# Top-k rows by an index table instead of a packed copy, in a graph and expert network on one core

**Profile.** One profiled execution on the slowest core, in us unless ns is written; L12 is line 12 of the kernel. 1 busy time (PEld: TensorE's weight loads), 2 busy tenths in 40 slices (PEclk: granted clock), 3 DMA queues, 4 the chain that ended last, 5 costly groups with the idle time before them and its releaser, 6 DMA issues. The chain is left out here.

```text
span 4975.4 us, 52368 instructions
## 1 busy us (share of the span) xinstructions
PE 3378.1 (68%) x14533; PEld 2488.0 (50%) x14533; DVE 2863.2 (58%) x8193; ACT 1589.7 (32%) x3687; POOL 2036.6 (41%) x2037
## 2 busy tenths in 40 slices
PE   6866756649989997777679859776710000079998
PEld 5655535526656665444368748665600000046665
DVE  7889858841231222999679967587869972000010
ACT  2278823321231121677534313233310000022222
POOL 0076647777710000777576300275334404711111
PEclk9977768869999999899889979899955555589999
DMA  7889877751233122788677547688858854821111
GB/s 247 283 312 319 272 195 260 246 159 39 67 109 99 60 60 79 262 279 280 213 214 235 172 165 244 213 304 278 283 211 281 281 196 151 306 73 63 51 58 46
DMA packets 316873, 953.55 MB, mean 192 GB/s; under 512 B 69589, under 2 KB 116922, under 8 KB 303682
## 3 DMA queue, kind: packets, MB, share of 16 engines
q1 hardware_dynamic: 210930, 701.22, 40.8%
q0 software_dynamic: 100208, 222.99, 15.4%
q10 hardware_dynamic: 5472, 26.15, 1.3%
HBM read 495.24 MB, written 486.42 MB: 197 GB/s over the span
## 5 line engine op out<-in xcount | busy, mean ns | idle before, releaser
L1691 PE MATMUL m_py<-m_w,m_ht 128*112 128x256 f32 x1856 | 405.4, 379 | 0.0
L1675 PE MATMUL m_ph<-m_xt,m_w 128*128 128x448 f32 x928 | 367.8, 556 | 35.6 <-ACT m_xt L1724 28.3
L977 POOL DMA_INDIRECT e_msg<-t_z,k_lane_i x235 | 244.7, 1041 | 335.9 <-POOLq L90 227.6
L2059 POOL DMA_INDIRECT d_yg<-t_y,k_from x160 | 157.4, 983 | 502.6 <-POOLq L90 454.1
L1691 PEld LDWEIGHTS m_py<-m_w,m_ht 128*112 128x112 f32 x1856 | 326.3, 177 | 69.7
L2526 PE MATMUL s_pc<-s_cnt,k_ones 128*128 128x1 f32 x66 | 19.4, 363 | 474.2 <-DVE s_cnt L2553 401.3
L1729 ACT ACTIVATE m_ht<-m_ph,m_b 128x448 f32<-128x448 f32 x224 | 133.1, 634 | 642.1 <-PE m_ph L1675 418.3
L1959 DVE TENSOR_TENSOR m_yt<-m_py,m_b 128x1024 f32<-128x1024 f32 x20 | 24.5, 1224 | 524.4 <-PE m_py L1891 524.4
L1748 DVE TENSOR_SCALAR m_ht<-m_ph,m_b 128x448 f32<-128x448 f32 x224 | 145.5, 679 | 296.1 <-PE m_ph L1675 294.4
L1098 POOL DMA_INDIRECT e_msg<-t_hp,k_src_pos x235 | 241.8, 1029 | 143.1 <-DVE e_run L1220 78.8
L1863 POOL DMA_INDIRECT out<-m_yt,m_io x80 | 77.9, 973 | 512.4 <-DVE m_io L1963 494.1
(11 more groups left out here) (406 smaller groups left out, 8884.7 us busy)
## 6 DMA issues: line engine op xcount, KB each, us to landing
t_sums<-e_run SPq DMA_DIRECT2D x94, 660.0 KB, 3.7
t_sel<-g_row SPq DMA_DIRECT2D x40, 1028.0 KB
s_rows<-t_sel SPq DMA_DIRECT2D x40, 1028.0 KB, 8.2
f_s<-t_sums SPq DMA_DIRECT2D x47, 660.0 KB
t_hp<-f_hp SPq DMA_DIRECT2D x47, 645.0 KB, 3.1
t_sums<-e_run SPq DMA_DIRECT2D x47, 645.0 KB, 6.0
t_slots<-h_blank ACTq DMA_DIRECT2D x38, 672.0 KB
m_xe<-t_slots SPq DMA_DIRECT2D x56, 448.0 KB, 5.2
```

The lines of the kernel that those rows point to most:

```text
L977: pool.indirect_dma_start(msg[:, i % NM, :], None, table, bass.IndirectOffsetOnAxis(ap=C["lane_i"][:, i, 0:1], axis=0)).then_inc(g_in[i % ...
L1675: i = pe.matmul(ph[f % 2][:, 0:NW], w1[:, k, c_, f * P:(f + 1) * P], xt[:, c_, :], start=(c_ == 0), stop=(c_ == KC - 1))
L1691: i = pe.matmul(py[b][0:R, j, :], ht[:, b, f, j * R:(j + 1) * R], w2[:, k, f, :], start=(f == 0), stop=(f == FC - 1))
L2059: pool.indirect_dma_start(yg_t[:, g % NY, j, :], None, T["y"], bass.IndirectOffsetOnAxis(ap=C["from"][:, g * J + j:g * J + j + 1], axis=0))\
```

**Timings so far.**

| | before |
|---|---|
| time, median of 3 | 4972.87 us (4971.35 to 4983.88) |
| profiled execution | 4977.23 us |
| its span | 4975.4 us |
| mean granted TensorE clock | 0.849 |
| PE / DVE / ACT / POOL busy | 3378.1 / 2863.2 / 1589.7 / 2036.6 us |
| `select_rows`: first instruction, last scatter issued | at 4056.64 us, at 4364.56 us |
| `two_layers`: first load issued | at 4372.59 us |

**Task.**

```python
def _L1_ffn_ref(x, attention_mask, wr, br, w1, b1, w2, b2):   # x: (1, 20000, 256), w1: (256, 1024)
    b, s, d = x.shape
    weights = (jnp.einsum('bsd,do->bso', x, wr) + br)[..., 0]
    k = max(1, int(CAPACITY * s))                              # CAPACITY = 0.5
    kk = k - 1 if k > 1 else 1
    _, idx = jax.lax.top_k(weights, k)
    sel_idx = idx[:, :kk]
    sel = jnp.take_along_axis(x, sel_idx[:, :, None], axis=1)
    h = jax.nn.gelu(jnp.einsum('bkd,dh->bkh', sel, w1) + b1)
    y = jnp.einsum('bkh,hd->bkd', h, w2) + b2
    w_sel = jnp.take_along_axis(weights, sel_idx, axis=1)
    y = y * w_sel[..., None]
    processed = jnp.zeros_like(x).at[batch_idx, sel_idx].set(y)
    return processed + x
...
x = x + _L1_ffn_ref(_layernorm(x, axis=-1)[None], ...)[0]
```

**Patch.** Three things change together. The threshold is found in 11 turns, one of a single bit and ten of three bits: each turn counts the rows for up to seven candidates at once. Instead of scattering the rows to `packed`, the stage builds a table of row numbers by place: one-hot tiles for the place's partition and column are multiplied on TensorE and summed in PSUM over all 40 groups, and the table stays in SBUF. The new `chosen_layers` gathers each block's rows from `sel` by that table with indirect transfers of GpSimd, four blocks ahead, and scatters the results by the same table; its loops are written out, the first layer of block n + 1 stands before the second layer of block n, and its weights are loaded from SyncE. `two_layers` and `packed` are gone, and `sel` loses the column of row numbers. In the diff most of the removed lines are left out; they stand in the kernel above.

```diff
--- before.py
+++ after.py
...
-SW = 2 * D + 2
+SW = 2 * D + 1
+SCOLS = SB * J
+DIGITS = (30, *range(27, -1, -3))
...
-                v.tensor_copy(row[:, :, 2 * D + 1].bitcast(I32), cols(C["ids"], g))
...
-def select_rows(nc, T, C):
+def choose_rows(nc, T, C):
...
+        hot_p = sb(c, nc, "s_hot_p", [P, NB, J, P])
+        hot_c = sb(c, nc, "s_hot_c", [P, NB, J, SCOLS])
...
+            sp.dma_start(steps_i[:, :, :], T["c_steps_i"]).then_inc(S["par"], 16)
+            sp.dma_start(steps_f[:, :, :], T["c_steps_f"]).then_inc(S["par"], 16)
         @block.tensor
         def _(pe):
...
+            for n in range(STEPS + 2):
+                w = 7 if 2 <= n <= STEPS else 1
                 pe.wait_ge(S["cnt"], n + 1)
...
+                pe.matmul(pc[:, 0:w], C["ones"][:, :], cnt[:, 0:w], start=True, stop=True).then_inc(S["tot"], 1)
+            pe.wait_ge(S["cnt"], STEPS + 3)
             pe.matmul(pp[:, 0:G], C["tri"][:, :], egs[:, :], start=True, stop=True)
             pe.matmul(pp[:, 256:256 + G], C["ones"][:, :], egs[:, :], start=True, stop=True).then_inc(S["tot"], 1)
...
+            pe.wait_ge(S["cnt"], STEPS + 4)
+            pe.matmul(pc[:, 0:1], C["tri"][:, :], cnt[:, 0:1], start=True, stop=True).then_inc(S["tot"], 1)
+            for g in range(G):
+                pe.wait_ge(S["hot"], g + 1)
+                for j in range(J):
+                    i = pe.matmul(pid[:, 0:SCOLS], hot_p[:, g % NB, j, :], hot_c[:, g % NB, j, :], start=(g == 0 and j == 0),
+                                  stop=(g == G - 1 and j == J - 1), skip_group_check=True)
+                i.then_inc(S["sum"], 1)
...
+            step.then(v.tensor_scalar(junk[:, 0, :], valid[:, :], 1.0, 3.0e38, ALU.subtract, ALU.mult))
+            step.then(v.tensor_tensor(u_t[:, :], u_t[:, :], junk[:, 0, :], ALU.add))
+            v.wait_ge(S["par"], 32)
+            for n, shift in enumerate(DIGITS):
+                k = min(7, (1 << (31 - shift)) - 1)
+                step.then(v.tensor_tensor(cand[:, 0:k], thr[:, 0:1].to_broadcast([P, k]), steps_i[:, n, 0:k], ALU.bitwise_or))
+                for a in range(k):
+                    i = v.scalar_tensor_tensor(junk[:, a, :], u_t[:, :], cand[:, a:a + 1].bitcast(F32), one[:, :], ALU.is_ge, ALU.mult,
+                                               accum_out=cnt[:, a:a + 1])
+                i.then_inc(S["cnt"], 1)
                 v.wait_ge(S["tot"], n + 2)
...
+                step.then(v.scalar_tensor_tensor(hits[:, 0:k], pc[:, 0:k], want[:, 0:1], steps_f[:, n, 0:k], ALU.is_ge, ALU.mult,
+                                                 accum_out=digit[:, 0:1]))
+                step.then(v.tensor_copy(add[:, :], digit[:, :]))
+                step.then(v.tensor_tensor(thr[:, :], thr[:, :], add[:, :], ALU.bitwise_or))
...
+            step.then(v.tensor_tensor(at_i[:, 0, :], pre[:, :], junk[:, 0, :], ALU.add))
+            v.tensor_scalar(at_i[:, 1, :], at_i[:, 0, :], P - 1, None, ALU.bitwise_and)
+            step.then(v.tensor_scalar(at_i[:, 2, :], at_i[:, 0, :], 7, (1 << 20) - 1, ALU.arith_shift_right, ALU.bitwise_and))
+            step.then(v.tensor_copy(at[:, :, :], at_i[:, 1:3, :]))
+            for g in range(G):
+                after(v, S["sum"], g - NB + 1)
+                v.tensor_tensor(hot_p[:, g % NB], C["iota"][:, 0:P].unsqueeze(1).to_broadcast([P, J, P]),
+                                at[:, 0, g * J:g * J + J].unsqueeze(2).to_broadcast([P, J, P]), ALU.is_equal)
+                for j in range(J):
+                    n = g * J + j
+                    i = v.tensor_scalar(hot_c[:, g % NB, j, :], C["iota"][:, 0:SCOLS], at[:, 1, n:n + 1], idf[:, n:n + 1],
+                                        ALU.is_equal, ALU.mult)
+                i.then_inc(S["hot"], 1)
+            v.wait_ge(S["sum"], G)
+            v.tensor_scalar(C["row_i"][:, 0, :], pid[:, 0:SCOLS], -1.0, 0.0, ALU.add, ALU.max)
+            step.then(v.tensor_scalar(free[:, :], pid[:, 0:SCOLS], 0.0, FAR, ALU.is_equal, ALU.mult))
+            step.then(v.scalar_tensor_tensor(C["row_i"][:, 1, :], pid[:, 0:SCOLS], -1.0, free[:, :], ALU.add, ALU.add))
+
+
+
+def chosen_layers(nc, T, C):
+
+
+    FC, NX = FF // P, 4
+    with Stage(nc) as c:
+        xe = sb(c, nc, "n_xe", [P, NX, J, SW])
+        w1 = sb(c, nc, "n_w1", [P, KC, FF])
+        w2 = sb(c, nc, "n_w2", [P, FC, D])
+        b1 = sb(c, nc, "n_b1", [P, FC])
+        b2 = sb(c, nc, "n_b2", [P, D])
+        xt = sb(c, nc, "n_xt", [P, KC, GROUP])
+        ht = sb(c, nc, "n_ht", [P, 2, FC, GROUP])
+        yt = sb(c, nc, "n_yt", [P, 2, J, D])
+        pxt = ps(c, nc, "n_pxt", [P, KC, 512])
+        ph = [ps(c, nc, f"n_ph{n}", [P, 512]) for n in range(2)]
+        py = [ps(c, nc, f"n_py{b}", [P, J, D]) for b in range(2)]
+        x_in = [sem(c, nc, f"n_x_in{b}") for b in range(NX)]
+        y_out = [sem(c, nc, f"n_y_out{b}") for b in range(2)]
+        names = ("par", "pt", "xt", "h", "ht", "y", "yt", "step")
+        S = {n: sem(c, nc, "n_s_" + n) for n in names}
+        block = c.enter_context(nc.Block())
+
+        @block.sync
+        def _(sp):
+            for out, in_ in ((w1[:, :, :], T["ffn_w1"][0].rearrange("(c p) f -> p c f", p=P)), (b1[:, :], T["ffn_b1"][0]),
+                             (w2[:, :, :], T["ffn_w2"][0].rearrange("(c p) d -> p c d", p=P)),
+                             (b2[:, :], T["ffn_b2"][0].partition_broadcast(P))):
+                sp.dma_start(out, in_).then_inc(S["par"], 16)
+
+        @block.gpsimd
+        def _(pool):
+            top = pool.to_reg(NP - 1)
+
+            def gather(n):
+                after(pool, S["yt"], n - NX + 1)
+                for j in range(J):
+                    a = n * J + j
+                    pool.indirect_dma_start(xe[:, n % NX, j, :], None, T["sel"],
+                                            bass.IndirectOffsetOnAxis(ap=C["row_i"][:, 0, a:a + 1], axis=0)).then_inc(x_in[n % NX], 16)
+
+            def scatter(n):
+                pool.wait_ge(S["yt"], n + 1)
+                for j in range(J):
+                    a = n * J + j
+                    pool.indirect_dma_start(T["out"], bass.IndirectOffsetOnAxis(ap=C["row_i"][:, 1, a:a + 1], axis=0),
+                                            yt[:, n % 2, j, :], None, bounds_check=top, oob_is_err=False).then_inc(y_out[n % 2], 16)
+
+            for n in range(NX):
+                gather(n)
+            for n in range(SB):
+                scatter(n)
+                if n + NX < SB:
+                    gather(n + NX)
+            for b in range(2):
+                pool.wait_ge(y_out[b], 16 * J * (SB // 2))
+
+        @block.tensor
+        def _(pe):
+            def turn(n):
+                pe.wait_ge(x_in[n % NX], 16 * J * (n // NX) + 16 * J)
+                after(pe, S["xt"], n)
+                for k in range(KC):
+                    for j in range(J):
+                        i = pe.transpose(pxt[:, k, j * P:(j + 1) * P], xe[:, n % NX, j, k * P:(k + 1) * P], C["ident"][:, :])
+                i.then_inc(S["pt"], 1)
+
+            def first(n):
+                pe.wait_ge(S["xt"], n + 1)
+                for f in range(FC):
+                    after(pe, S["ht"], n * FC + f - 1)
+                    for k in range(KC):
+                        i = pe.matmul(ph[f % 2][:, :], w1[:, k, f * P:(f + 1) * P], xt[:, k, :], start=(k == 0), stop=(k == KC - 1))
+                    i.then_inc(S["h"], 1)
+
+            def second(n):
+                after(pe, S["yt"], n - 1)
+                for j in range(J):
+                    for f in range(FC):
+                        if j == 0:
+                            pe.wait_ge(S["ht"], n * FC + f + 1)
+                        i = pe.matmul(py[n % 2][:, j, :], ht[:, n % 2, f, j * P:(j + 1) * P], w2[:, f, :], start=(f == 0),
+                                      stop=(f == FC - 1))
+                i.then_inc(S["y"], 1)
+
+            turn(0)
+            pe.wait_ge(S["par"], 64)
+            first(0)
+            turn(1)
+            for n in range(SB):
+                if n + 1 < SB:
+                    first(n + 1)
+                if n + 2 < SB:
+                    turn(n + 2)
+                second(n)
+
+        @block.scalar
+        def _(act):
+            act.wait_ge(S["par"], 64)
+            for n in range(SB):
+                act.wait_ge(S["pt"], n + 1)
+                after(act, S["h"], n * FC)
+                act.copy(xt[:, :, :], pxt[:, :, :]).then_inc(S["xt"], 1)
+                after(act, S["y"], n - 1)
+                for f in range(FC):
+                    act.wait_ge(S["h"], n * FC + f + 1)
+                    act.activation(ht[:, n % 2, f, :], ph[f % 2][:, :], ACT.Gelu_apprx_tanh, bias=b1[:, f:f + 1]).then_inc(S["ht"], 1)
+
+        @block.vector
+        def _(v):
+            step = Steps(v, S["step"])
+            v.wait_ge(S["par"], 64)
+            for n in range(SB):
+                y, x = yt[:, n % 2], xe[:, n % NX]
+                v.wait_ge(S["y"], n + 1)
```

(183 more changed lines are left out.)

6 lines of the change are left out of this document (2 added, 4 removed).

**Outcome.** The kernel now needs 3.7% less time.

| | before | after |
|---|---|---|
| time, median | 4976.32 us (4971.35 to 4983.88, 4 runs) | 4793.85 us (4779.54 to 4803.6, 4 runs) |
| ratio, 95% interval | | 0.963 (0.9602 to 0.9658) |
| profiled execution, its span | 4977.23, 4975.4 us | 4779.54, 4777.6 us |
| mean granted TensorE clock | 0.849 | 0.865 |
| PE / DVE / POOL busy | 3378.1 / 2863.2 / 2036.6 us | 3426.2 / 2903.3 / 1958.8 us |

A forecast was written before the change was run, and what follows sets the result against it. The search was taken as alternating VectorE and a tiny matmul, the packing as GpSimd-bound, the last layers as TensorE-bound. Packing -207, search -44, table +69 and copy -4 summed to -186 us: 4788 us expected, range 4762 to 4825 us.

The forecast's parts named there:

- The search: In the threshold search: a three-bit digit costs an estimated 4.1 us, 43 us in all instead of 87.7 us, so -44 us.
- What bounded the packing: In the packing: GpSimd is the limit, issuing a scatter each 1.28 us (0.97 busy, 0.30 between), 215 us in all.
- Gathers are free beside TensorE: In the last layers: eight indirect transfers take GpSimd 10.2 us a block, far under TensorE's 28 us, so nothing changes.
- the way to end slower that was named: In the last layers: gathers landing over 9.5 us a block late give back 190 us, about 4980 us; chance of slower 0.02.
- The table: New VectorE work: 1.45 to 1.85 us a group, 66 us for 40, plus 3 us of steps, +69 us; TensorE hidden behind.
- The upper end of the range: In the table of places: TensorE at its half clock is the limit, and the kernel takes 4825 us.
- The closing of the stage: Between the packing and the last layers: the closing of 8.0 us (4364.56 to 4372.59) stays after the change.
- The packing term: In the choosing stage: removing the 215 us packing but keeping the closing of 8.0 us gives -207 us.
- The second update: In the second update, ahead of the choosing: the dropped copy may give 4 us.

**Why the prediction was right in the whole, and where its steps missed.**

**The main cause.** The kernel became faster by 3.7% (4976.32 to 4793.85 us, ratio 0.963 with the interval 0.9602 to 0.9658) because 160 scatters that GpSimd issued one after the other, while TensorE and VectorE stood idle, left the path. They and the stage's closing took 215.0 us of the trace. The gathers and the table of row numbers that took their place put 71.9 us on the path. With the old search kept, this exchange alone made the kernel 140 us faster (4977.62 to 4837.43 us, ratio 0.972). The search of three bits a turn gives the rest: put alone into the old kernel it made it 53 us faster (4984.76 to 4931.6 us, ratio 0.9895), and the two ratios multiplied are 0.962.

**What bounded the packing: as forecast.** GpSimd was named as the limit, with 1.28 us a scatter (0.97 busy, 0.30 between). The DMA engines were busy for 0.86 of that stretch, at 299 GB/s, so traffic was a near rival. The groups of the kernel before, the packing's scatters and those of the last layers (busy us, mean ns, idle before):

```profile
L2516 POOL DMA_INDIRECT t_packed<-s_rows,s_io x160 | 155.7, 973 | 200.9 <-ACT s_io L2539 150.3 <-issue 43.1 <-DMA s_rows<-t_sel 7.4
...
L1863 POOL DMA_INDIRECT out<-m_yt,m_io x80 | 77.9, 973 | 512.4 <-DVE m_io L1963 494.1 <-issue 18.3
```

A scatter holds GpSimd for 973 ns in both, though in the last layers the DMA share is only 0.15 (4400 to 4700 us). So its price did not follow the load of the DMA engines. Traffic entered in a small way, through the loads of the rows: GpSimd waited 7.4 us for them. With only the search changed that wait was 1.5 us, and the packing with its closing 212.1 instead of 215.0 us. The Trainium skill says in "DMA: Bandwidth & Descriptors", section "SWDGE vs HWDGE vs iDMA", that for transfers issued from GpSimd software on that engine computes the descriptors; these rows are in line with it.

**Gathers are free beside TensorE: as forecast.** GpSimd needs about 10 us for the eight transfers of a block, and TensorE, whose blocks follow each other every 28.4 us in the trace after, needs all of that time. The last layers took 602.8 us before and 601.8 us after, though GpSimd has twice the transfers. With 64 more gathers in them they took 603.5 us; with all 80 gathers done once ahead of them, where TensorE has nothing to do, they took 703.6 us. So a gather costs 1.25 us on an empty path and next to nothing under the matmuls. That also disposes of the way to end slower that was named, gathers that land 9.5 us a block too late: TensorE waited for one only at the start, 12.6 us, and its first dense matmul came 14.3 us after the stage's first load, against 14.1 us before.

**The search: right in kind, 8% off in size of a turn.** 4.1 us was put down for a turn of three bits, and it takes 3.77 us, since a counting pass follows the one before after 0.31 us although it lasts 0.38. The search came out at -48.7 us instead of -44. Of these 4.7 us the turns are 3.4; most of the rest is rounding (87.7 less 43 is 44.7) and fewer steps ahead of the first turn.

**The table: near in size, wrong in what holds it.** 66 us for 40 groups and 3 us of steps were put down, on the ground that TensorE would hide behind VectorE if its clock rises. Measured: 70.9 us and 0.4 us. The clock did not rise: the trace grants 0.50, the lower level of 1.2 GHz, from the first to the last group, although TensorE is shown busy in 20.0 of 20.0 us. VectorE's own pace is 1.54 us a group, TensorE's at that clock 1.71 us. With half of the matmuls left out the stretch from the first one-hot to the first reading of the sums fell from 70.3 to 62.5 us; with half of the column one-hots left out it stayed at 69.8 us and VectorE waited 0.55 us in 36 of the 40 groups. So TensorE holds the table, at a price of about 8 us. That the forecast of 66 us came near is luck: its terms for VectorE, 1.45 to 1.85 us a group, were 0.11 us too high in the middle, which hid most of the 0.17 us that TensorE adds. The upper end of the range, 4825 us, was given to TensorE at its half clock as the limit, 37 us above the forecast; that case came true and cost 8 us. The Trainium skill says in "TensorE: Matmul & The Clock Gate", section "What's actually happening", that sustained activity releases the throttle. By that rule this stretch would run at the full clock and take VectorE's 62 us; the trace does not bear it out here. In the last layers the clock did rise: it was 0.53 from 4190 to 4194 us, where their first dense matmuls ran, and 1.00 from there to 4700 us. Why it stayed down in the table was not tried.

**The closing of the stage: missed by 7 us.** The 8.0 us between the start of the last scatter and the next stage were taken for a fixed cost of changing stages and kept in the sum. After the change the gap from the last table instruction to the first load is 0.9 us. GpSimd ends the packing by waiting for its last scatters, which land a median of 5.7 us after their issue; the table ends with nothing in flight. That this wait is most of the old gap fits these figures; no run took it away alone. The packing term should have been -214 and not -207 us.

**The second update: missed.** 4 us were put down for the copy of the row numbers, four elements in each of 40 groups, that the stage ahead of the choosing no longer makes. Up to its last copy that stage took 383.4 us before (3666.63 to 4050.02) and 382.7 us after (3661.23 to 4043.90): 0.7 us. Up to the first instruction of the next stage it took 390.0 and 390.1 us. In the timeline before, the copy of the last group starts at 4049.78 us, 0.08 us after the copy ahead of it, and the next one follows at 4049.85 us, so 40 of them could give 3 us at most. Why even that did not come is not shown.

The misses of 7, 5, 4 and 3 us partly cancel: -186 us were forecast, -192.5 us is what the changed stretches of the two traces give, and -182.5 us is the difference of the medians, with executions of the changed kernel 24 us apart. So that the median of 4793.85 us lies 6 us from the forecast of 4788 us says little of its single terms. (That forecast is also 1 us above its own sum, 4972.87 less 186.)

**What to carry to other kernels.**

Read the price of an indirect transfer from GpSimd's row, and then ask what stands beside it: 80 gathers ahead of a TensorE-bound stage added 102 us to it (601.8 to 703.6 us), and 64 more beside its matmuls 1.7 us. A compaction pass whose only reader is such a stage is better replaced by a small table of indices, as long as the table costs less than the pass, here 72 us against 215 us. A gap between two stages is no constant: here it was 8.0 us behind scatters in flight and 0.9 us with nothing in flight.
